# A two-layer decoder: the first expert layer on tokens sorted by expert, rows moved by indirect transfers

### What is the reference?

```python
x = _layernorm(x + _L0_attn_ref(x, ...))        # causal, 16 heads
x = _layernorm(x + _L0_xattn_ref(x, ctx, ...))  # 64 context keys and 64 own keys
x = _layernorm(x + _L0_ffn_ref(x, ...))         # 8 experts, 2 choices of each token
x = _layernorm(x + _L1_attn_ref(x, ...))        # convolution and a scan over time, 16 states
x = _layernorm(x + _L1_xattn_ref(ctx, x, ...))
x = _layernorm(x + _L1_ffn_ref(x, ...))         # attention and 8 experts, 1 choice

# _L0_ffn_ref: MOE_DIM = 256, TOP_K = 2
topk_logits, topk_idx = jax.lax.top_k(router_logits, TOP_K)
topk_weights = jax.nn.softmax(topk_logits, axis=-1)
sort_idx = jnp.argsort(expert_ids, axis=0)
x_sort = x_flat[token_ids_sort]
gate, up = jnp.split(ragged_dot(x_sort, moe_w13, group_sizes), [MOE_DIM], axis=-1)
out_dispatch = ragged_dot(silu(gate) * up, moe_w2, group_sizes)
out_flat = zeros.at[token_ids_sort].add(out_dispatch * w_sort[:, None])
```

### Which lines change?

The first expert layer too works on sorted rows. Ranks and places are found for both choices, each stream scatters its rows twice (eight indirect transfers of 128 rows), loads fifteen sorted tiles, transposes them, and each tile does one 512-column product (gate and up side by side), SiLU, a product with "up", two transposes and two down products. The results are stored, gathered twice, and weighed row by row. The gate spreading goes. The strings of turns are new, and the last layer uses the same functions with eleven tiles.

```diff
+EARLY = 15
...
+                def scatter(k, src):
+                    for i in range(TILES):
+                        nc.gpsimd.indirect_dma_start(
+                            x_rows[s], bass.IndirectOffsetOnAxis(ap=PLACES[s][:, k, i:i + 1], axis=0), src[s][:, i, :],
+                            None).then_inc(sem["rows_moved"][s], 16)
+                        yield True
...
+                pool.wait_ge(sem["places_ready"][s], 1)
+                pool.wait_ge(sem["cleared"], 32)
+                yield from scatter(0, X)
+                yield from scatter(1, X)
+                pool.wait_ge(sem["sorted_moved"][s], 16 * 2 * len(groups(EARLY)))
+                yield from gather(0, OH)
+                yield from gather(1, XB)
                 yield from rstd(2)
...
+                for t in range(EARLY + 2):
+                    if t < EARLY:
+                        dve.wait_ge(sem["act_ready"][s], t + 1)
+                        if t >= 2:
+                            dve.wait_ge(sem["turned_psum"][s], 12 + t - 1)
+                        nc.vector.tensor_tensor(early_part(s, 1, t), W[s][:, t % 4, 256:512], early_part(s, 0, t), ALU.mult
+                                                ).then_inc(sem["hidden_ready"][s], 1)
+                        yield True
+                    if t >= 2:
+                        dve.wait_ge(sem["down_psum"][s], t - 1)
+                        nc.vector.tensor_copy(sorted_y(s, EARLY)[:, t - 2, :], W[s][:, (t - 2) % 4, 0:P]
+                                              ).then_inc(sem["sorted_ready"][s], 1)
+                        yield True
+                dve.wait_ge(sem["rows_moved"][s], 16 * 4 * TILES)
+                for i in range(TILES):
+                    j = nc.vector.scalar_tensor_tensor(out=R[s][:, i, :], in0=OH[s][:, i, :], scalar=SM[s][:, 6, i:i + 1],
+                                                       in1=X[s][:, i, :], op0=ALU.mult, op1=ALU.add)
...
-                    if kind == "up":
-                        dve.wait_ge(sem["act_ready"][s], 2 * e + c + 1)
-                        dve.wait_ge(sem["moe_psum"][s], AT0[what] + 1)
-                        if e >= 2:
-                            dve.wait_ge(sem["down_psum"][s], e - 1)
-                        nc.vector.tensor_tensor(moe_hidden(s, e, c), W[s][:, AT0[what] % 3, :], moe_act(s, e, c),
-                                                ALU.mult).then_inc(sem["hidden_ready"][s], 1)
-                        yield True
...
+                yield from rank_tokens(1)
+                yield from turn_sorted(EARLY, len(groups(EARLY)))
+                pe.wait_ge(sem["places_ready"][s], 2)
+                pe.wait_ge(sem["expert_loaded"], 16 * 5)
+                owner = {}
+                for t in range(EARLY + 2):
+                    if t < EARLY:
+                        if t % 4 == 0:
+                            owner.update(owners_of(t, EARLY))
...
+                        mm(W[s][:, t % 4, :], sorted_xt(s, t), moe_flat[:, bass.ds(owner[t], 512)]
+                           ).then_inc(sem["moe_psum"][s], 1)
+                        yield True
+                    if 1 <= t <= EARLY:
+                        pe.wait_ge(sem["hidden_ready"][s], t)
                         for c in range(2):
...
+                            j = nc.tensor.transpose(W[s][:, (t - 1) % 4, c * P:c * P + P],
+                                                    early_part(s, 1, t - 1)[:, c * P:c * P + P], ident)
+                        j.then_inc(sem["turned_psum"][s], 1)
+                        yield True
+                    if t >= 2:
+                        pe.wait_ge(sem["turned_ready"][s], 12 + t - 1)
+                        for c in range(2):
+                            j = mm(W[s][:, (t - 2) % 4, 0:P], early_part(s, 2, t - 2)[:, c * P:c * P + P],
+                                   moe_flat[:, bass.ds(owner[t - 2] + (4096 + c * P), P)], start=(c == 0), stop=(c == 1))
+                        j.then_inc(sem["down_psum"][s], 1)
+                        yield True
...
-                    if kind == "gate":
-                        i = mm(W[s][:, bank, :], w13[:, e, c * P:c * P + P], xt(s))
-                    elif kind == "up":
-                        pe.wait_ge(sem["gain_ready"][s], e + 1)
-                        i = mm(W[s][:, bank, :], w13[:, e, 256 + c * P:256 + c * P + P], gain0(s, e))
-                    else:
-                        i = spread_gate(0, bank, e, 24)
```

More of the change, by code:

```diff
@@ L32 @@
[L32 to L40, removed]
@@ L79 @@
         "taps_ready"]
[L82 to L96, removed]
 def post_norm_decoder(nc, a, out):
@@ L154, in post_norm_decoder @@
         SM = two("SM", [P, 8, TILES])
-        G3 = two("G3", [P, TILES, 24], BF16)
+        HOT = two("HOT", [P, TILES, E], BF16)
         COUNT = two("COUNT", [P, E, 4])
         START = two("START", [P, 3, E])
-        PLACE = two("PLACE", [P, 2, TILES, E])
-        PLACES = two("PLACES", [P, TILES], I32)
+        PLACE = two("PLACE", [P, 3, TILES, E])
+        PLACES = two("PLACES", [P, 2, TILES], I32)
         OWNER = two("OWNER", [1, 2, 16, E])
@@ L249, in late_hidden @@
[L249 to L257, removed]
@@ L258, in post_norm_decoder, with sorted_xt, early_part, late_part @@
-        groups = [slice(0, 4), slice(4, 8), slice(8, LATE)]
+        def sorted_xt(s, t):
+            return flat_big(s)[:, t * P:t * P + P]
+        def early_part(s, k, t):
+            at = EARLY * P + 512 * k + 256 * (t % 2)
+            return flat_big(s)[:, at:at + 256]
+        def late_part(s, k, t):
+            at = LATE * P + 1024 * k + 512 * (t % 2)
+            return flat_big(s)[:, at:at + 512]
+        def groups(tiles):
+            return [slice(t, min(t + 4, tiles)) for t in range(0, tiles, 4)]
@@ L260, in ssm, with late_bank @@
+        def late_bank(t):
+            return (t + 3) % 4
+        x_rows = [nc.dram_tensor(f"x_rows{s}", (EARLY * P, P), F32, kind="Internal").ap() for s in STREAMS]
+        y_rows = [nc.dram_tensor(f"y_rows{s}", (EARLY * P, P), F32, kind="Internal").ap() for s in STREAMS]
         def ssm(s, k):
@@ L325, in steps, with move_sorted @@
                 yield True
+                def move_sorted(tiles, rows, made):
+                    sp.wait_ge(sem["rows_moved"][s], 16 * rows)
+                    rows_in = x_rows[s][0:tiles * P, :].rearrange("(j p) d -> p j d", p=P)
+                    for g in groups(tiles):
+                        sp.dma_start(sorted_x(s, tiles)[:, g, :], rows_in[:, g, :]).then_inc(sem["sorted_moved"][s], 16)
+                    yield True
+                    rows_out = y_rows[s][0:tiles * P, :].rearrange("(j p) d -> p j d", p=P)
+                    for g in groups(tiles):
+                        sp.wait_ge(sem["sorted_ready"][s], made + g.stop)
+                        sp.dma_start(rows_out[:, g, :], sorted_y(s, tiles)[:, g, :]).then_inc(sem["sorted_moved"][s], 16)
+                        yield True
+                yield from move_sorted(EARLY, 2 * TILES, 0)
                 if s == 1:
                     for t in STREAMS:
-                        sp.wait_ge(sem["projected"][t], 3)
+                        sp.wait_ge(sem["down_psum"][t], EARLY)
                     for e in range(0, E, 2):
@@ L335, in steps @@
                 yield True
[L336 to L339, removed]
-                yield True
[L341 to L345, removed]
+                yield from move_sorted(LATE, 5 * TILES, EARLY)
                 for i in range(TILES):
@@ L447, in steps @@
                 yield True
[L448 to L460, removed]
+                pool.wait_ge(sem["places_ready"][s], 3)
+                yield from scatter(0, XB)
+                pool.wait_ge(sem["sorted_moved"][s], 16 * 2 * (len(groups(EARLY)) + len(groups(LATE))))
+                yield from gather(0, OH)
                 yield from rstd(7)
@@ L616, in steps @@
                 yield from x_transposed(5, 2, "ln2_w", "ln2_b")
-                for k, g in enumerate(groups):
-                    act.wait_ge(sem["xT_psum"][s], 7 + k)
-                    nc.scalar.activation(sorted_xt(s)[:, g.start * P:g.stop * P], W[s][:, k, 0:(g.stop - g.start) * P],
+                for k, g in enumerate(groups(LATE)):
+                    act.wait_ge(sem["xT_psum"][s], 11 + k)
+                    nc.scalar.activation(flat_big(s)[:, g.start * P:g.stop * P], W[s][:, k, 0:(g.stop - g.start) * P],
                                          ACT.Identity, bias=col("ln2_b"), scale=col("ln2_w")
@@ L808, in steps, with places @@
                 yield True
+                def places(count_at, hots):
+                    start = START[s]
+                    dve.wait_ge(sem["router_psum"][s], count_at)
+                    step(nc.vector.tensor_tensor(
+                        COUNT[s][:, :, :], W[s][:, 3, 96:96 + E].unsqueeze(2).broadcast_to([P, E, 4]),
+                        part(second, SECOND, "filled").unsqueeze(1).broadcast_to([P, E, 4]), ALU.is_gt))
```

(127 more changed lines are left out.)

264 lines of the change are left out of this document (111 added, 153 removed).

### What does the profiler show before the change?

How to read it: one execution, slowest core, us unless ns; L and a number is a source line. 1 busy time by engine, 2 the same in 40 slices (tenths; PEclk the granted TensorE clock), 3 DMA queues, 4 the chain that set the end, 5 groups by cost and what they waited for, 6 DMA issues and landing times.

```text
span 637.7 us, 8681 instructions
## 1 busy us (share of the span) xinstructions
PE 494.7 (78%) x3526; PEld 308.5 (48%) x3526; DVE 398.3 (62%) x618; ACT 241.6 (38%) x362; POOL 163.4 (26%) x122
## 2 busy tenths in 40 slices
PE   7888788988899999886983655677768677698970
PEld 3666567777355554433331212133435565575850
DVE  4873756453633423798799999997967735351321
ACT  4444643333622134343452333222525553544331
POOL 2022100001000003166475757434520022021113
PEclk9796956556799999799995898888979876698976
DMA  8940000000000000005100000010010000102111
GB/s 307 417 160 1 3 1 1 2 1 2 0 1 0 1 1 0 0 2 209 54 0 1 0 0 1 0 36 0 1 35 2 2 1 30 34 17 79 38 42 45
DMA packets 12630, 24.33 MB, mean 38 GB/s; under 512 B 1168, under 2 KB 8464, under 8 KB 12048
## 3 DMA queue, kind: packets, MB, share of 16 engines
q1 hardware_dynamic: 12080, 22.74, 9.9%
q0 software_dynamic: 512, 1.05, 0.6%
HBM read 21.30 MB, written 3.93 MB: 40 GB/s over the span
## 4 chain that ended last, share of the span: by engine, by line
PE 51%; DVE 28%; issue 8%; ACT 7%; POOL 3%; DMA 3%; SPq 0%; DVEq 0%; ACTq 0%; POOLq 0%
PE banks L1013 41%; DVE KM L900 9%; PE banks L1028 7%; DVE KM L905 3%; ACT BIG L484 3%; DVE KM L886 2%; DVE MX L676 2%; DVE BIG L679 2%; DVE ST L655 1%; ACT X L502 1%; DVE BIG L876 1%; POOL RS L391 1%; DMA OH<-late_y_rows,PLACES 1%; POOL OH L457 1%; PE banks L1371 1%
## 5 line engine op out<-in xcount | busy, mean ns | idle before, releaser
L439 POOL TENSOR_TENSOR KM<-V,BIG 128x1024 f32<-128x1024 f32 x32 | 92.0, 2878 | 93.0 <-ACT V L590 92.8
L1013 PE MATMUL banks<-SPLITS,select_b 96*128 96x512 bf16 (+1 forms) x112 | 44.3, 417 | 53.7 <-DVE KM L905 25.7
L391 POOL TENSOR_TENSOR RS<-VE,minus_half 128x4 f32<-128x4 f32 x16 | 18.2, 1139 | 261.9 <-DVE VE L665 261.9
L900 DVE TENSOR_TENSOR_SCAN KM<-KM 128x1024 f32<-128x1024 f32 x32 | 80.9, 2528 | 1.3 <-POOL KM L439 1.3
L1013 PE MATMUL banks<-moe,BIG 128*128 128x128 f32 (+1 forms) x476 | 78.2, 316 | 3.0 <-DVE BIG L999 2.8
L1013 PE MATMUL banks<-KM,second 128*128 128x512 f32 x128 | 73.7, 707 | 3.2 <-DVE KM L905 3.2
L1013 PE MATMUL banks<-V,BIG 128*64 128x18 f32 (+2 forms) x1152 | 55.4, 241 | 18.9 <-ACT BIG L484 18.8
L1013 PEld LDWEIGHTS banks<-V,BIG 128*64 128x64 f32 x1152 | 52.0, 186 | 32.6 <-ACT BIG L484 29.4
L1013 PEld LDWEIGHTS banks<-moe,BIG 128*128 128x128 f32 x476 | 61.4, 201 | 12.7 <-issue 12.2
L1028 PE MATMUL banks<-second,BIG 128*128 128x128 f32 x288 | 57.2, 366 | 11.5 <-ACT BIG L480 11.5
L484 ACT COPY BIG<-banks 128x1024 f32<-128x1024 f32 x36 | 36.4, 1013 | 77.7 <-PE banks L1028 77.7
(11 more groups left out here) (174 smaller groups left out, 676.3 us busy)
## 6 DMA issues: line engine op xcount, KB each, us to landing
moe<-in_w_dram SPq DMA_DIRECT2D x8, 512.0 KB, 11.2
KM<-in_ctx_keys_dram SPq DMA_DIRECT2D x2, 1024.0 KB, 16.1
moe<-in_w2b_dram SPq DMA_DIRECT2D x4, 512.0 KB, 7.9
late_x_rows<-in_zeros_dram SPq DMA_DIRECT2D x2, 704.0 KB, 18.5
V<-in_ones_at_dram SPq DMA_DIRECT2D x2, 576.0 KB, 7.1
V<-in_ctx_values_dram SPq DMA_DIRECT2D x2, 576.0 KB, 16.2
mid<-in_mid_dram SPq DMA_DIRECT2D x1, 1128.0 KB, 8.9
V<-in_wide_values_dram SPq DMA_DIRECT2D x2, 544.0 KB, 3.6
```

The source lines that it names most:

```text
L391: nc.gpsimd.tensor_tensor(RS[s][:, :], VE[s][:, :], minus_half[:, :], ALU.pow).then_inc(sem["rstd_ready"][s], 1)
L439: nc.gpsimd.tensor_tensor(states(s, n), key_copies(s, n).unsqueeze(1).broadcast_to([P, 2, TOK]), XU[s], ALU.mult).then_inc(sem["drive_read ...
L900: step(nc.vector.tensor_tensor_scan(state, decays(s, n).rearrange("p c t -> p (c t)"), state, 0.0, ALU.mult, ALU.add))
L1013: return nc.tensor.matmul(out_, lhsT, rhs, start=start, stop=stop, skip_group_check=True)
```

### What were the times without the change?

| | before |
|---|---|
| time, median of 3 runs (us) | 637.68 (637.18 to 639.31) |
| profiled execution, own time (us) | 639.62 |
| its span (us) | 637.7 |
| TensorE products, busy us (share) | 494.7 (78%) |
| TensorE weight loads | 308.5 (48%) |
| VectorE | 398.3 (62%) |
| ScalarE | 241.6 (38%) |
| GpSimd | 163.4 (26%) |
| TensorE's granted clock, mean share of full speed | 0.832 |

### Did it help?

The kernel now needs 0.98% more time.

The kernel with the change takes 646.68 us (median of 4 runs, 642.70 to 653.08); the kernel before, run with it, takes 638.49 (637.18 to 641.32). The ratio is 1.0098, 95% interval 1.0057 to 1.0139: about 1% slower, against 622 us forecast. By these the change costs 6.6 us. The profiled execution of after is its shortest, 642.7 us with a span of 640.9 at a mean granted clock of 0.798, and the two traces differ by 3.2 us of span only.

What follows compares the result with a forecast made beforehand. TensorE was taken to bound the first expert layer, VectorE the scan behind it. The first stream's 15 us delay, about half won back, started the scan 8 us later; filled VectorE gaps took 15 us off the end: 622 us, 602 to 642.

Steps and rivals of the forecast that it cites:

- TensorE's part: First expert layer: a sorted tile costs about 1.8 us, fifteen 27 us; 19 us less per stream, 38 in all.
- The transport: Row moves in the first expert layer: 16.4 us through sorted loads, 3 for ranks and places, 14.6 for store and gathers.
- The streams' exits: Leaving the first expert layer: first stream some 15 us later, second some 30 to 35 us earlier.
- Preparation on a freer TensorE: Before the scan: first stream wins back about half its delay, so the scan starts some 8 us later.
- VectorE, freed of expert products, fills its gaps: I put 15 us on the end.: In the scan: with both streams ready, VectorE fills idle time and the kernel ends 15 us sooner.
- That VectorE limits the stretch: In the scan: VectorE is the limit, busy 39.79 of 40 us.
- The other side that the forecast named: First stream's 15 us reach the scan whole, full VectorE gives none back: about 650 us; chance of slower 0.20.

### Why was the prediction wrong?

**The main cause.** The end of the kernel hangs on the moment when the first stream reaches the scan over time, since the scan of both streams then takes the same 197 us (196.9 before, 197.4 after), whatever the second stream has won. The change took 40 us of work from TensorE, but the first stream's way to the scan got no shorter: it now waits for 17 us of row moves (scatters and sorted loads) ahead of its tiles and 14 (stores and gathers) behind them, and its last tiles stand in TensorE's queue behind the second stream's. The scan started at 275.42 us, before at 274.90. What was saved went to the second stream, which left the layer 24.8 us earlier (268.46, before 293.26) and gained nothing by it. Three runs show it. With the scatters, loads, stores and gathers left out, and the products kept, the kernel took 631.8 us and the scan started 17.0 us earlier. With all of the change in place and only the first stream's last tiles put ahead of the second's in the strings of turns, it took 635.4 us in place of 645.0, and the scan started 11.7 us earlier. And the kernel before, with 15.8 us of TensorE's work for the second stream alone cut out, gained 5.5 us, and its scan started 7.3 us earlier and was no shorter (198.8 us).

**TensorE's part: right.** The forecast was 1.8 us a sorted tile, with the transposes of its input, and 38 us saved in all; it was 1.75 us (1.52, and 0.23 for the transposes) and 40.0.

**The transport: right.** Forecast 16.4 us from the first scatter to the loaded tiles, and 14.6 from the store to the rows; measured 16.9 and 13.7. The 3 us put ahead of it for ranks and places were 8.0.

**The streams' exits: the directions right, the sizes not.** The forecast had the first stream leave the layer 15 us later and the second 30 to 35 earlier; the first left 7.4 later and the second 24.8 earlier. The first stream's way through the layer, from the router's logits to the sum, grew by more than forecast, 64.9 to 83.6 us: 8.0 to the first scatter, 16.9 of transport, 45.0 in which TensorE does its 26 us of transposes and tiles and the second stream's in between, and 13.7 to the sum. The forecast had counted 27 for the tiles, as if the first stream had TensorE for itself. Queues take their steps in the fixed order of the turns: TensorE waited 4.65 us for the second stream's rows while the first stream had tiles left, and VectorE waited 4.27 us for the first stream's gather while tiles of the second stood behind it. Against that, the first stream began the layer 11.3 us earlier under the new turns (its logits were read at 147.66 us, before at 158.95), and the second 7.0 later (171.86, before 164.83); the forecast had no term for either.

**Preparation on a freer TensorE: right in direction.** The forecast was that the first stream would win back half of its delay before the scan; it won back 6.9 of 7.4 us, with 44.2 us from the sum to the first scan against 51.1. The scan was to start 8 us later and started 0.5 later.

**The step that failed: "VectorE, freed of expert products, fills its gaps: I put 15 us on the end."** The sum had the scan start 8 us later and the kernel end 15 us sooner, so the scan and what follows had to become 23 us shorter, and no row gave these. VectorE was idle for only 14.5 us in the whole scan before, and was busy for 39.79 of 40 us in the stretch that the forecast itself showed, so there were no such gaps to fill. VectorE was hardly freed either: its busy time fell by 2.6 us in the whole kernel. And the second stream's earlier exit filled none: in the scan VectorE was busy 181.0 of 198 us, before 182.5 of 197. From the first scan to its end the kernel took 362.8 us before and 365.5 after. A wait came in place of those that went. The second stream's sixteen input products now come into the queue of TensorE in one block between two rounds of the first stream's scan, and VectorE stands for 9.79 us; the timelines of TensorE and VectorE after:

```profile
285.01 7.20 PE L1016 MATMUL banks<-PADX,winj 128*128 128x512 f32 x16 [0.46 <-ACT PADX L556]
...
293.32 1.21 DVE L929 TENSOR_TENSOR KM<-banks,BIG 128x1008 f32<-128x1008 f32 x1 [9.79 <-PE banks L1016]
```

Before, they came in two blocks of eight with a step of the scan between them, and VectorE waited 1.80 and 1.18 us; the first block and the wait behind it:

```profile
305.00 3.63 PE L1013 MATMUL banks<-PADX,winj 128*128 128x512 f32 x8
...
308.88 1.21 DVE L886 TENSOR_TENSOR KM<-banks,BIG 128x1008 f32<-128x1008 f32 x1 [1.80 <-PE banks L1013]
```

No run splits the block in the new kernel, so what it costs there is not shown.

That VectorE limits the stretch was itself right: when the second stream's reciprocal in it was replaced by writing a constant, which took 3.6 us from VectorE, the scan became 3.7 us shorter in the trace (193.7), although the time, 642.9 us against 645.0, does not show it clear of the spread. The other side that the forecast named, with VectorE giving nothing back in a scan that it already fills, had this mechanism, at 650 us; only the 15 us of delay that it expected at the scan's start did not come.

**What stays open.** A late start of the scan explains why nothing was won. It doesn't explain all of the 1% lost. In the profiled executions 0.5 us is lost before the scan, 0.5 in it and 2.2 behind it; two other executions were 2.3 and 5.6 us longer and have no trace. The loss lies behind the scan's start in the changed kernel's other traces too: with all of the scan's work in place, its first scan to its end took 365.5 to 370.0 us, and both traces of the kernel before have 362.8. The order of turns only moves it: with the order of before put back from the late scan on, the part behind the scan took 164.2 us in place of 168.1, but the scan 204.8 in place of 197.4, and the kernel 650.0. The slower of these three executions have lower mean granted clocks (642.7 us at 0.798, 645.0 at 0.793, 648.3 at 0.791), but no run changed the clock alone, and with the old order behind the scan a run of 649.2 us had 0.797 and one of 646.9 had 0.786. So why the stretch is longer stays open.

### What carries over to other kernels?

Time taken from a busy engine counted here only on the stream that starts the next limiting stage; ask which stream leaves first and whether its own latency falls, ahead of adding up what both save. Before putting down a gain from filled gaps, add up the idle time that is there: 14.5 us of 197 here. Sorting rows traded work on an engine for some 31 us of transport per stream, and without it the next stage began 17.0 us earlier. Where two streams share queues with a fixed order, try the leading stream's last steps ahead of the follower's first: that alone was worth 9.6 us between the medians and 7.1 between the traces.

### What did the hardware show that was not expected?

Eight scatters of 128 rows each go one behind the other on GpSimd, 1.26 us apart (0.96 of issue and 0.30 of gap), and eight gathers, from 219.94 to 228.73, 1.25 us apart. The Trainium skill, "DMA: Bandwidth & Descriptors", section "Issuing engine by pattern", names GpSimd as the engine that issues indirect transfers; the trace agrees, with all of them on GpSimd, so that they stood in one queue with its other work: VectorE finished its part of the second stream's normalization at 163.38 us, and GpSimd took up the next step at 165.73, when the first stream's last scatter had been issued.

Some of VectorE's operations were longer beside GpSimd's. Four weighed sums take 1.13 us at 232.51 and 3.31 at 269.62, in the timeline of after:

```profile
232.51 1.13 DVE L893 SCALAR_TENSOR_TENSOR R<-XB,SM,R 128x128 f32<-128x128 f32 x4
...
269.62 3.31 DVE L893 SCALAR_TENSOR_TENSOR R<-XB,SM,R 128x128 f32<-128x128 f32 x4
269.91 2.35 POOL L447 TENSOR_TENSOR KM<-V,BIG 128x1024 f32<-128x1024 f32 x1 [8.10 <-ACT V L595]
```

The second time a product of GpSimd lies within them, and they grew by 2.18 us, nearly the 2.35 of that product. The Trainium skill, "SBUF — State Buffer", section "SBUF: two separate sides", says that VectorE and GpSimd share a pair of ports as an exclusive lock, also for a VectorE operation with two inputs in SBUF against a GpSimd operation that reads SBUF; the trace agrees, with 2.18 of 2.35 us. In the next such pair it was GpSimd's product that took longer, 4.44 us from 275.41, beside the first scan's 2.28 from 275.42.

Where TensorE had more gaps after the change, its granted clock was lower: from 231 to 266 us it was busy 31.86 of 35 us at a granted clock of 0.96 before, and 23.78 at 0.75 after. Four 512-column products of the first scan rounds took 1.88 us at 283.29 before, at a granted clock of 1.00, and 3.50 at 279.42 after, at 0.54, near the lower of its two levels (1.2 and 2.4 GHz), behind waits of 3.18 and 3.02 us. So a part of the time saved by fewer products came back in slower ones; what that cost at the end no run shows.
